# State space loop: g table in PSUM, one product bank and one result bank, x and y tables laid channel by channel

**Profile.** One profiled execution on the slowest core, in us unless ns is written; L12 is line 12 of the kernel. 1 busy time (PEld: TensorE's weight loads), 2 busy tenths in 40 slices (PEclk: granted clock), 3 DMA queues, 4 the chain that ended last, 5 costly groups with the idle time before them and its releaser, 6 DMA issues. The chain is left out here.

```text
span 3469.7 us, 63938 instructions
## 1 busy us (share of the span) xinstructions
PE 2900.4 (84%) x23688; PEld 2429.3 (70%) x23688; DVE 2256.3 (65%) x3306; ACT 1587.5 (46%) x2768; POOL 1111.1 (32%) x1242
## 2 busy tenths in 40 slices
PE   0554738988898889888988898876999999999999
PEld 0553526776777677767776677753888888888888
DVE  8994969888877878797878887855322322332331
ACT  0112636666665756566656666645322322322231
POOL 3661404443444345444544353430000000000100
PEclk9999969999999999999999999987999999999999
DMA  2035632222222222222222222214000000000000
GB/s 56 0 49 137 227 80 89 80 83 84 86 86 80 89 77 98 71 86 89 99 71 74 89 98 80 86 50 158 13 13 26 13 14 26 13 14 23 16 13 13
DMA packets 86299, 230.21 MB, mean 66 GB/s; under 512 B 10400, under 2 KB 28320, under 8 KB 85792
## 3 DMA queue, kind: packets, MB, share of 16 engines
q1 hardware_dynamic: 83744, 217.92, 19.6%
q10 hardware_dynamic: 2304, 8.42, 0.7%
HBM read 179.25 MB, written 47.06 MB: 65 GB/s over the span
## 5 line engine op out<-in xcount | busy, mean ns | idle before, releaser
L874 PE MATMUL m_pi<-m_xn,w_hi 128*128 128x257 f16 x4608 | 799.2, 278 | 52.4 <-ACT m_acc L1010 34.8
L874 PE MATMUL m_pi<-m_xn,w_lo 128*128 128x257 f16 x2304 | 636.2, 276 | 0.0
L874 PEld LDWEIGHTS m_pi<-m_xn,w_hi 128*128 128x128 f16 x4608 | 444.7, 99 | 144.3 <-ACT m_acc L1010 43.4
L1172 DVE SCALAR_TENSOR_TENSOR m_acc<-m_xb,m_cw,m_acc 128x257 f32<-128x257 f32 x960 | 439.3, 526 | 98.5 <-ACT m_acc L1010 98.4
L1190 DVE TENSOR_TENSOR_SCAN m_dec<-m_dec,m_ident 128x386 f32<-128x386 f32 x512 | 444.6, 930 | 62.9 <-DMA m_dec<-scratch_a 61.7
L1611 ACT ACTIVATE f_sg<-f_pg,ws_ug 128x257 f32<-128x257 f32 x256 | 122.2, 477 | 730.4 <-PE f_pg L1526 730.2
L1663 DVE SCALAR_TENSOR_TENSOR f_mid<-f_pu,ws_ug,f_sg 128x257 f32<-128x257 f32 x256 | 124.3, 485 | 439.5 <-PE f_pu L1526 439.5
L1526 PE MATMUL f_pg<-f_x,ug_hi 128*128 128x257 f16 x2048 | 355.8, 274 | 16.6 <-issue 9.6
L1526 PE MATMUL f_pu<-f_x,ug_hi 128*128 128x257 f16 x2048 | 356.2, 274 | 0.0
L1280 POOL TENSOR_TENSOR m_tailx<-m_xs,m_tailw 128x2 f32<-128x2 f32 x128 | 24.5, 191 | 882.1 <-DVE m_yg L1223 788.5
L874 PE MATMUL m_pi<-m_yn_hi,o_hi 128*128 128x257 f16 x1024 | 282.4, 276 | 5.5 <-POOL m_yn_lo L1298 5.5
(11 more groups left out here) (220 smaller groups left out, 6195.9 us busy)
## 6 DMA issues: line engine op xcount, KB each, us to landing
m_dec<-scratch_a SPq DMA_DIRECT2D x128, 772.0 KB, 4.1
p_wst<-in_W_in SPq DMA_DIRECT2D x16, 576.0 KB, 5.0
p_hb<-scratch_h SPq DMA_DIRECT2D x16, 514.0 KB, 6.0
scratch_xn<-p_xsp ACTq DMA_DIRECT2D x16, 514.0 KB, 4.6
m_xn<-scratch_xn SPq DMA_DIRECT2D x16, 514.0 KB, 4.4
m_hb<-scratch_h SPq DMA_DIRECT2D x32, 257.0 KB, 3.7
scratch_h<-m_h SPq DMA_DIRECT2D x32, 257.0 KB, 3.6
f_h<-scratch_h SPq DMA_DIRECT2D x16, 514.0 KB, 4.3
```

Source lines behind the costliest of these rows:

```text
L874: ins = nc.tensor.matmul(dst, w(k), x(k), start=k == 0 and m == 0, stop=k == k_tiles - 1 and m == 2)
L1172: STT(out=acc[:, slot, j, :], in0=xb[:, slot, j, k:k + L], scalar=cw[:, c + j, k:k + 1], in1=acc[:, slot, j, :], op0=ALU.mult, op1=ALU.add ...
```

**Timings so far.**

| | before |
|---|---|
| median of 3 executions | 3474.03 us (3473.42 to 3475.41) |
| the profiled execution's own time | 3471.31 us |
| its span | 3469.7 us |
| loop of chunks: first product to end of the last copy out | 80.21 to 280.55 us |
| VectorE busy in 150 to 180 us | 30.00 of 30.00 us |
| GpSimd busy in 150 to 180 us | 20.27 us |
| TensorE matmuls busy in 150 to 180 us | 18.39 us |
| ScalarE busy in 150 to 180 us (copies of 0.63 us) | 3.15 us |
| granted TensorE clock in 150 to 180 us | 1.00 |
| second half of the stores: first issue, next stage's first operation | 280.58, 306.71 us |

**Task.**

```python
dt = exp(log_dt)
dtA = A * dt[:, None]                              # complex, (256, 64)
Ct = B[None] * C / (1.0 - dtA / 2) * dt[:, None]   # C: (16, 256, 64) complex
dA = (1.0 + dtA / 2) / (1.0 - dtA / 2)
V = exp(log(dA)[:, :, None] * l)                   # l = 0 .. 511
K = 2.0 * einsum('chn,hnl->chl', Ct, V).real       # (16, 256, 512)
```

**Patch.**

- `gr` is copied by ScalarE to PSUM (`gtable`), in two of the four banks of `room`, and the g product reads it there.
- `bay` and `ps` are left with one bank each. VectorE does each sum right behind its product, and each product waits for the sum before it; TensorE waits for the copy of the chunk before.
- `xj` and `yj` are built in the memory of the output tile `ht`, and ScalarE turns them into `xh`, `yh` (`[P, NH, 16]`), which the loop reads; the copy of the class token comes behind that.

```diff
-        xj, yj = sb("s4_xj", [P, 16, NH]), sb("s4_yj", [P, 16, NH])
+        xh, yh = sb("s4_xh", [P, NH, 16]), sb("s4_yh", [P, NH, 16])
...
+        flat = ht[:, :, :, :].rearrange("p k b l -> p (k b l)")
+        xj, yj = (flat[:, 16 * NH * i:16 * NH * (i + 1)].rearrange("p (j h) -> p j h", h=NH) for i in range(2))
...
-        bay = [room[:, i, :] for i in range(2)]
-        ps = [room[:, 2 + i, :].rearrange("p (h a c) -> p h a c", h=8, a=4) for i in range(2)]
+        gtable = room[:, 0:2, :].rearrange("p b (a h) -> p (b a) h", h=NH)
+        bay = room[:, 2, :]
+        ps = room[:, 3, :].rearrange("p (h a c) -> p h a c", h=8, a=4)
...
-            act.wait_ge(cls_in, 16)
-            act.activation(ht[:, :, :, 0], bcast(cls[:, :], 2, NB), ACT.Identity).then_inc(cls_done, 1)
             act.wait_ge(levels, 1)
             act.activation(factor[:, 0, :, :], er[:, 0:4, :], ACT.Identity).then_inc(factored, 1)
             act.activation(factor[:, 1, :, :], ei[:, 0:4, :], ACT.Identity).then_inc(factored, 1)
+            act.wait_ge(doubled, 1)
+            act.activation(yh[:, :, :], yj.rearrange("p j h -> p h j"), ACT.Identity).then_inc(turned, 1)
+            act.activation(xh[:, :, :], xj.rearrange("p j h -> p h j"), ACT.Identity).then_inc(turned, 1)
             act.wait_ge(pool_chain, 2 + 6 * 3)
-            act.wait_ge(doubled, 1)
             act.activation(table[:, :, :], cr[:, :, :], ACT.Identity).then_inc(tabled, 1)
+            act.wait_ge(params, 1)
+            act.activation(gtable, gr[:, :, :], ACT.Identity).then_inc(gtabled, 1)
+            act.wait_ge(turned, 2)
+            act.wait_ge(cls_in, 16)
+            act.activation(ht[:, :, :, 0], bcast(cls[:, :], 2, NB), ACT.Identity).then_inc(cls_done, 1)
...
                 def products(s, step):
                     hs = 2 * HC * i + HC * s
-                    out = bay[(3 * s + step) % 2]
-                    if not (static(i) and 3 * s + step < 2):
-                        dve.wait_ge(uv_ready, 6 * i + 3 * s + step - 1)
+                    out = bay
+                    if not (static(i) and s == 0 and step == 0):
+                        dve.wait_ge(uv_ready, 6 * i + 3 * s + step)
                     if step == 1:
-                        g3 = bcast(gr[:, :, bass.ds(hs, HC)].rearrange("p a h -> p h a"), 3, NB)
+                        g3 = bcast(gtable[:, :, bass.ds(hs, HC)].rearrange("p a h -> p h a"), 3, NB)
...
-                    x3 = bcast(xj[:, :, hh].rearrange("p j h -> p h j"), 2, 8)
+                    x3 = bcast(xh[:, hh, :], 2, 8)
...
                 products(0, 0)
+                sums(0, 0)
                 products(0, 1)
-                sums(0, 0)
                 sums(0, 1)
                 products(0, 2)
+                sums(0, 2)
                 products(1, 0)
-                sums(0, 2)
                 sums(1, 0)
                 products(1, 1)
+                sums(1, 1)
                 products(1, 2)
-                sums(1, 1)
                 sums(1, 2)
 
+            dve.wait_ge(turned, 2)
             dve.wait_ge(tabled, 1)
+            dve.wait_ge(gtabled, 1)
...
             pool.wait_ge(params, 1)
+            pool.wait_ge(turned, 1)
...
-                    y3 = bcast(yj[:, :, hs].rearrange("p j h -> p h j"), 2, 8)
+                    y3 = bcast(yh[:, hs, :], 2, 8)
...
                     pe.wait_ge(uv_ready, 3 * n + 3)
-                    if not static(i):
-                        pe.wait_ge(evac, n - 1)
+                    if not (static(i) and s == 0):
+                        pe.wait_ge(evac, n)
                     for h in range(HC):
-                        last = nc.tensor.matmul(ps[s][:, h, :, :], v[:, s, h, :], uu[:, s, h, :],
+                        last = nc.tensor.matmul(ps[:, h, :, :], v[:, s, h, :], uu[:, s, h, :],
                                                 start=True, stop=True)
```

More of the change, by code:

```diff
@@ L129, in s4_phase @@
         levels, factored, doubled, tabled = sem("s4_levels"), sem("s4_factored"), sem("s4_doubled"), sem("s4_tabled")
+        gtabled = sem("s4_gtabled")
+        turned = sem("s4_turned")
         powers, pool_chain = sem("s4_powers"), sem("s4_pool_chain")
@@ L183, in evacuate @@
                     act.activation(ht[:, :, :, bass.ds(2 * HC * i + (1 + HC * s), HC)],
-                                   ps[s].rearrange("p h a c -> p a c h"),
+                                   ps.rearrange("p h a c -> p a c h"),
                                    ACT.Identity).then_inc(evac, 1)
@@ L273, in sums @@
                     n = 2 * i + s
-                    src = bay[(3 * s + step) % 2]
+                    src = bay
                     if step == 0 and not static(i):
```

**Forecast.** VectorE was taken to bound the loop: a chunk falling from 6.15 to about 4.75 us saves 45 us over 32 chunks, less 4 us for a later start, net 41 us, 3433 us; predicted 3434 us, range 3420 to 3453.

**Outcome.** New time over old: 0.992, so faster.

| | before | after |
|---|---|---|
| median | 3473.42 us (3466.51 to 3475.41, 5 runs) | 3443.54 us (3439.67 to 3452.27, 5 runs) |
| span of the profiled execution | 3469.7 us | 3444.4 us |
| first product of the loop | 80.21 us | 88.64 us |
| end of the last copy out | 280.55 us | 250.94 us |
| loop | 200.3 us | 162.3 us |

The changed kernel takes 0.992 of the time before (95% interval 0.9908 to 0.9932). The stage ends 30.0 us earlier: the loop is 38.0 us shorter and starts 8.4 us later, and the wait for the last stores is about as long as it was. The medians differ by 29.9 us, so on the whole nothing behind the stage has to be explained.

A forecast was written before the change was run, and what follows sets the result against it.

The forecast's parts named there:

- The g product takes 0.7 us from PSUM beside a running GpSimd: VectorE's product with g in the chunk loop: from 2.54 us to 0.7 us with g in PSUM, beside a running GpSimd.
- The x products fall to the 0.68 us of the sums: VectorE's two products with xj per chunk: from 1.0 us each to 0.68 us, by reading a contiguous operand.
- Each operation waits for the one before: VectorE's six chained operations per chunk on single banks: 0.72 us apart, 4.3 us, with waits on computed values 4.7 us.
- TensorE and the copy out alternate in 4.6 us: Per chunk, 3.6 us of matmuls and a 0.63 us copy out take turns, with hand-overs about 4.6 us.
- The loop starts 4 us later: Before the loop: ScalarE's two turns take 7.5 us, then table and g copies, against VectorE free at 80.2 us.
- 0.35 us more for each chained step: Slower case in the loop: a chunk takes 6.3 us, slow strided turns add 10 us, total 3490 us; chance of slower 0.03.

**Why the prediction was right.**

The forecast was 3434 us (3420 to 3453) and faster; measured are 3443.54 us, 30 us faster than before (ratio 0.992, 0.9908 to 0.9932). The direction and the mechanism hold, the gain was put a third too high, and two terms account for that.

**The main cause, stated outright.** The loop of 32 chunks is bound by VectorE, and a chunk fell from 6.15 to 4.97 us. Laying the x and y tables channel by channel is the part that does most by itself: with that alone the kernel took 3449.13 us, 26.5 us less than the 3475.65 us of the kernel before in the same series, and a chunk 5.18 us. It takes VectorE's two x products from 1.00 to 0.68 us, and GpSimd's `vt` from 2.55 to 2.03 us; since VectorE's g product, which starts 0.3 to 0.7 us behind `vt`, ends 0.55 us behind `vt`'s end, it ended earlier too (2.54 to 2.22 us), though nothing of it was changed. The move of g to PSUM and the single banks that make room for it then add only the rest: the loop's end came from 255.61 to 250.94 us, which the totals are too noisy to show (0.9931 of the time before, 0.9914 to 0.9947, against 0.992). These shares hang on the order in which the parts are added, since both parts shorten the same wait: with g in PSUM, single banks and the serial order, but the x and y tables strided as before, the kernel took 3459.36 us, 16.3 us less than before.

**The g product takes 0.7 us from PSUM beside a running GpSimd.** Right: 0.70 us. The reason given, that the product is held up by GpSimd because both its inputs lie in SBUF, was shown by swapping GpSimd's two operations, so that `vt` runs beside the g product from nearly its start. In the changed kernel with g put back into SBUF the swap took the product from 0.94 to 2.0 us and the kernel from 0.9945 of the time before (0.9927 to 0.9962) to 1.0018 (1.0006 to 1.003); with g in PSUM the product stayed at 0.70 us and the kernel was 0.9906 of the time before (0.989 to 0.9923). The SBUF page of the Trainium skill ("SBUF — State Buffer", section "SBUF: two separate sides") says that a GpSimd operation that reads SBUF and a VectorE operation with two SBUF inputs take a shared pair of ports exclusively, whichever starts first for its whole length. The trace agrees, in both directions: the GpSimd operation behind such a product pays as well, `ut` 1.55 us in place of 1.10 in each chunk, and once `vt`, 2.99 us in place of 2.55.

What the prediction did not see is that the single-bank order already undoes most of this wait: before, g started 0.33 or 0.66 us behind `vt`'s start; in the changed kernel it starts 1.6 us behind, where little of `vt` is left. In the changed kernel with g put back into SBUF the product took 0.94 us and the kernel 3452.94 us. So of the 1.85 us a chunk that g lost, the move to PSUM is worth only 0.24 us a chunk in that order (5.21 to 4.97 in the traces), 7.1 us at the end of the loop; the intervals of the two totals (0.9927 to 0.9962, and 0.9908 to 0.9932) just overlap. The sum was not wrong for it, as it took the parts together.

**The x products fall to the 0.68 us of the sums.** Right: 0.70 us, and 1.03 us when the strided tables were put back. The same page of the Trainium skill (section "Door 1: The DMA port swizzle") speaks of SBUF lines of 16 bytes and a penalty for each access that goes to a new one; with a step of 1024 bytes a slower read is what it leads one to expect, and the trace agrees.

**Each operation waits for the one before: 4.7 us a chunk, about 0.78 us for each of the six.** The first mis-sized term. Six chained operations with hand-overs took 4.97 us: 0.73 us from start to start where the addresses are fixed numbers, but 0.82 to 0.88 us for five of the six inside the loop. The prediction took its step from a stretch of straight code. The chunk had been put at 4.75 us in the end; 0.22 us more is 7 us in 32 chunks. With the single banks and the serial order alone the kernel took 0.9996 of the time before (0.9986 to 1.0005): g fell from 2.54 to 1.11 us, and the chain of waits took it back.

**TensorE and the copy out alternate in 4.6 us.** Right: from the first matmul of a chunk to the end of its copy out took 4.44 us, below VectorE's 4.97 us. TensorE waited for VectorE in each chunk, 1.3 us, and not for its single bank.

**The loop starts 4 us later.** The second mis-sized term: it started 8.4 us later. The turns were put at 3.75 us each, the pace of a contiguous copy (1.88 us for 2048 elements); reading with a step of 1024 bytes, 4096 elements took 7.25 us. The prediction named this risk and still allowed little for it: at its own pace the two turns and the two copies end some 2 us behind VectorE's work, so about 2 us of its 4 were left for the strided reads, which cost 7. Of the 8.4 us, 7.8 came with the turns alone (the loop then started at 88.02 us); the g copy behind them is the rest. ScalarE worked 17.4 us on two turns and two copies while VectorE had 8.6 us of work left.

Together: 45 - 7 = 38 us from the loop, less 8.4 us at its start, is the 30 us (29.6 at the loop's end) by which the stage ends earlier. That a slower kernel could come of 0.35 us more for each chained step did not occur; the extra was about 0.04 us a step over the 0.78 us assumed.

**What to carry to other kernels.**

Where two engines share a resource by turns, the wait that a profile puts on one operation is the rest of the other engine's operation: so first try to shorten that operation, before giving up buffers to move an operand. Starting the victim later helps its own time, but here the single banks that did so cost as much as they won (0.9996 of the time before). When two parts of a change attack the same wait, run each by itself: their gains do not add up. Look at the step of the innermost dimension of every operand: a layout fixed once outside a loop paid for itself twice here, on both engines, and cost time only where the transposing copies stood ahead of the loop. A chain of dependent operations has to be priced with the steps measured inside a loop, where addresses and wait counts are computed, not in straight code.

**What the runs showed of the hardware that was not expected.**

- The loser of the contest between VectorE and GpSimd waits in full and then runs at its own pace (0.55 us of 0.69 left behind `vt`'s end for 512 elements), and the GpSimd operation behind it starts late in its turn: `ut` took 1.55 us beside g in SBUF, 1.10 us beside g in PSUM.
- An innermost step of 1024 bytes in one input costs all three engines: VectorE 1.03 against 0.70 us for 512 elements, GpSimd 2.55 against 2.03 us for 1024, ScalarE 7.25 us for 4096 elements against 1.85 us for 2048 contiguous ones. (That contiguous copy goes to PSUM; a contiguous operation of ScalarE from SBUF to SBUF, in the stage behind, took 1.06 us for 1028 elements, so it is not the destination that costs.)
- Dependent VectorE operations of 512 elements start 0.73 us apart in straight code, and 0.82 to 0.88 us for five of six inside the loop; independent ones started 0.60 us apart in the loop of the kernel before. For one of the five, the sum behind the g product, the extra 0.1 us went away when GpSimd's two operations were swapped and that sum came to wait for the same count as the sum before it; its addresses are fixed, so there it is the computed wait count that seems to cost. How the extra divides between address and wait count for the products was not tried.
